# Score and key-major products of an attention kernel issued as four column tiles of TensorE

## What was changed

Each score and each keyed product was one matmul with 128 weight columns. It becomes four matmuls of 32 weight columns, each at its own column tile of the array and with its own 32 partitions of the same PSUM bank, over the same 512 moving columns. The semaphore is raised by the fourth. Everything else stays.

```diff
@@ pe_score
             wait(pe, s_rowmax, tile_no - back + 1)
-            nc.tensor.matmul(score_bank[bank][:], QS[0:STACK, par, head, t * P:(t + 1) * P],
-                             KS[0:STACK, par, head, :], start=True, stop=True).then_inc(s_score, 1)
+            for j in range(P // 32):
+                last = nc.tensor.matmul(score_bank[bank][32 * j:32 * j + 32, :],
+                                        QS[0:STACK, par, head, t * P + 32 * j:t * P + 32 * j + 32],
+                                        KS[0:STACK, par, head, :], start=True, stop=True, tile_position=(0, 32 * j))
+            last.then_inc(s_score, 1)
@@ pe_keyed
             wait(pe, s_exp, tile_no - 1)
-            nc.tensor.matmul(keyed_bank[i % 2][:], KS[0:FULL, par, head, t * P:(t + 1) * P],
-                             QS[0:FULL, par, head, :], start=True, stop=True).then_inc(s_keyed, 1)
+            for j in range(P // 32):
+                last = nc.tensor.matmul(keyed_bank[i % 2][32 * j:32 * j + 32, :],
+                                        KS[0:FULL, par, head, t * P + 32 * j:t * P + 32 * j + 32],
+                                        QS[0:FULL, par, head, :], start=True, stop=True, tile_position=(0, 32 * j))
+            last.then_inc(s_keyed, 1)
```

## The program it belongs to

```python
# x: (8, 512, 256); 16 heads of 16; LN = layer norm without scale and shift
def attn(x):                                   # x is already normed
    q, k, v = (x @ W.T for W in (Wq, Wk, Wv))  # split into 16 heads, rope on q and k by the batch's index
    s = einsum('bhqd,bhkd->bhqk', q, k) / sqrt(16)
    return einsum('bhqk,bhkd->bhqd', softmax(s), v)
def ffn(x):                                    # 4096 tokens, 8 experts, top 1 by x @ centroids.T
    e = argmax(x @ centroids.T)
    return sigmoid(x . centroids[e]) * expert_e(x) + (1 - sigmoid(...)) * x   # 256 -> 1024 -> 256
x = x + LN(attn(LN(x)))
x = x + LN(ffn(LN(x)))
```

## The kernel as it stood

| | |
|---|---|
| timed executions | 823.74 us median (823.71 to 825.29, 3 runs) |
| profiled execution | 825.24 us, span 823.5 us |
| PE busy | 789.6 us (96%), 4704 matmul records |
| PEld, DVE, ACT, POOL busy | 445.7 (54%), 586.7 (71%), 487.2 (59%), 333.9 us (41%) |
| L582 score | 512 records of 385 ns, 194.7 us busy |
| L589 keyed | 512 records of 382 ns, 194.1 us busy |
| L596 values | 992 records of 605 ns, 132.1 us busy |
| L1237 VectorE row maximum | 512 of 680 ns, 335.2 us busy |
| L1043 ScalarE exponential | 512 of 599 ns, 292.8 us busy |
| chain that ended last | PE 86%; L596 14%, L582 13%, L589 11% |
| granted TensorE clock, 60 to 540 us | 1.00 of full speed (2.4 GHz) |

### Profiler output for the unedited kernel

How to read it: one execution, slowest core, us unless ns; L and a number is a source line. 1 busy time by engine, 2 the same in 40 slices (tenths; PEclk the granted TensorE clock), 3 DMA queues, 4 the chain that set the end, 5 groups by cost and what they waited for, 6 DMA issues and landing times.

```text
span 823.5 us, 14470 instructions
## 1 busy us (share of the span) xinstructions
PE 789.6 (96%) x4704; PEld 445.7 (54%) x4704; DVE 586.7 (71%) x1400; ACT 487.2 (59%) x1104; POOL 333.9 (41%) x530
## 2 busy tenths in 40 slices
PE   7799999999999999999999998899999999999994
PEld 3433333333433433433433432399999998888893
DVE  2898888788878878878878789564787544446542
ACT  2376767777777777777777667644344434454341
POOL 3212214514514505505504402345565555557532
PEclk9999999999999999999999999999999999999997
DMA  4423123223223124124114135687666786666640
GB/s 145 117 67 111 36 82 92 79 84 97 77 75 108 60 80 115 60 76 128 54 46 123 61 134 209 231 351 234 228 225 222 283 336 232 224 234 211 240 144 4
DMA packets 62659, 117.64 MB, mean 143 GB/s; under 512 B 9775, under 2 KB 48435, under 8 KB 56051
## 3 DMA queue, kind: packets, MB, share of 16 engines
q1 hardware_dynamic: 57305, 102.02, 37.3%
q0 software_dynamic: 4992, 14.43, 5.0%
q10 hardware_dynamic: 288, 0.26, 0.1%
HBM read 78.54 MB, written 13.50 MB: 112 GB/s over the span
## 4 chain that ended last, share of the span: by engine, by line
PE 86%; DVE 6%; ACT 3%; issue 1%; SPq 1%; DMA 1%; POOL 0%; POOLq 0%; DVEq 0%; ACTq 0%
PE value_bank L596 14%; PE score_bank L582 13%; PE keyed_bank L589 11%; PE score_bank L823 8%; PE misc L833 8%; PE keyed_bank L823 7%; PE value_bank L833 7%; PE misc L535 6%; PE misc L544 3%; DVE row_max L1237 3%; ACT store L1043 2%; PE misc L554 2%; PE score_bank L813 1%; PE misc L530 1%; PE score_bank L930 1%
## 5 line engine op out<-in xcount | busy, mean ns | idle before, releaser
L1237 DVE TENSOR_REDUCE row_max<-score_bank 128x1 f32<-128x512 f32 x512 | 335.2, 680 | 76.6 <-PE score_bank L582 73.6
L1043 ACT ACTIVATE store<-keyed_bank 128x512 f32<-128x512 f32 x512 | 292.8, 599 | 135.7 <-PE keyed_bank L589 132.6
L582 PE MATMUL score_bank<-store 96*128 96x512 bf16 x512 | 194.7, 385 | 6.6 <-DVE row_max L1237 4.0
L589 PE MATMUL keyed_bank<-store 99*128 99x512 bf16 x512 | 194.1, 382 | 5.9 <-ACT store L1043 4.6
L582 PEld LDWEIGHTS score_bank<-store 96*128 96x128 bf16 x512 | 49.4, 97 | 156.2 <-DVE row_max L1237 115.7
L596 PE MATMUL value_bank<-store,values 128*32 128x512 f32 x992 | 132.1, 605 | 0.1
L589 PEld LDWEIGHTS keyed_bank<-store 99*128 99x128 bf16 x512 | 49.6, 98 | 90.0 <-ACT store L1043 61.1
L1095 ACT ACTIVATE store<-score_bank,wqkv_room 128x128 f32<-128x128 f32 x152 | 43.6, 376 | 63.2 <-PE score_bank L823 63.2
L1686 POOL TENSOR_TENSOR parts<-rest,parts 128x512 bf16<-128x512 f32 x32 | 37.0, 1158 | 102.6 <-ACT parts L1006 101.5
L833 PE MATMUL misc<-store 128*128 x304 | 68.8, 380 | 0.0
L1095 ACT ACTIVATE store<-keyed_bank,wqkv_room 128x128 f32<-128x128 f32 x128 | 36.4, 369 | 53.3 <-PE keyed_bank L823 53.3
(11 more groups left out here) (215 smaller groups left out, 1012.7 us busy)
## 6 DMA issues: line engine op xcount, KB each, us to landing
store<-w1t SPq DMA_DIRECT2D x26, 1024.0 KB, 6.3
store<-parts SPq DMA_DIRECT2D x190, 128.0 KB, 2.4
values<-w1t SPq DMA_DIRECT2D x13, 1024.0 KB, 4.9
store<-w2t SPq DMA_DIRECT2D x12, 1024.0 KB, 8.2
rows_dram<-rows SPq DMA_DIRECT2D x8, 1024.0 KB, 4.5
wqkv_room<-pack SPq DMA_DIRECT2D x39, 134.0 KB, 5.7
x_in<-x SPq DMA_DIRECT2D x8, 512.0 KB, 3.8
x_res<-x SPq DMA_DIRECT2D x8, 512.0 KB, 3.8
```

The costliest lines, as they stand in the source:

```text
L582: nc.tensor.matmul(score_bank[bank][:], QS[0:STACK, par, head, t * P:(t + 1) * P], KS[0:STACK, par, head, :], start=True, stop=True).then_ ...
L589: nc.tensor.matmul(keyed_bank[i % 2][:], KS[0:FULL, par, head, t * P:(t + 1) * P], QS[0:FULL, par, head, :], start=True, stop=True).then_i ...
L1043: nc.scalar.activation(probs[:, g % 2, j, c, :], keyed_bank[i % 2][:], ACT.Exp).then_inc(s_exp, 1)
L1237: nc.vector.reduce_max(row_max[:, k, i:i + 1], score_bank[score_place(i)[0]][:], AX).then_inc(s_rowmax, 1)
```

## A guess before measuring

TensorE was taken to set the attention's pace. About 50 more round trips at 0.24 us gave 12 us, exposed weight loads up to 9 more, about a third vanishing: +12 us, 836 us, range 823 to 863.

## Timing with the edit

New time over old: 1.0249, so slower.

The changed kernel takes 845.58 us (median of 3, 844.01 to 846.84) against 823.74 us: ratio 1.0249, 95% interval 1.0233 to 1.0265. It is slower by 21.8 us. (The two medians alone divide to 1.0265; over 13 later executions the kernel before had a median of 824.89 us, so some 21 us is the safer figure.) The profiled execution took 845.58 us, its span is 843.8 us, 20.3 us more than before.

What follows compares the result with a forecast made beforehand.

Steps and rivals of the forecast that it cites:

- The streaming work stays the same if four tiles run side by side: Score and keyed products on TensorE: four column tiles side by side stream as long as one matmul, 0.22 us per product.
- Issue shouldn't bind: Score and keyed products: issuing four tiled records at 0.04 us each needs 0.16 us, less than the product's 0.22 us.
- The much slower case: Split products: if weight load and matmul pairs can't issue steadily in 0.055 us, 0.01 us more on each of 4096 is 41 us.
- The value blocks lose their round trip of 0.24 us each: Value blocks now stand among tiled products, so each saves its 0.24 us change from full array to column tiles and back.
- Each full-array job costs the same 0.24 us, and a float32 weight load may be exposed, up to 9 us more: Some 180 full-array jobs each make a 0.24 us round trip; weight loads exposed behind changes add up to 9 us.
- About a third of the whole vanishes in steps where the keyed product waits for ScalarE: Attention steps: about a third of the added cost should vanish where the keyed product waits for ScalarE anyway.
- The way to the other side: Job steps have slack, value steps none: 124 x 0.24 us saved, half given back, about 810 us; faster overall 0.17.

## Afterwards

### Why the prediction had the direction and the mechanism right, and its size too small

The measured outcome, 21.8 us slower, has one main cause: TensorE pays at each change between the full array and column tiles, and the change moved the boundary between the two forms to where there are more and dearer changes. Before, only the value blocks and the experts' scores were in column tiles, 124 + 7 blocks. After, the products are column tiles as well and each of 175 full-array jobs between them (projections and transposes; 7 more stand ahead of the first keyed product) is an island. The number that shows it: with the projections issued as column tiles too, and all products still split, the kernel took 823.5 us instead of 845.6; with the projections tiled alone and no product split it took 844.2 us instead of 823.7.

Point by point:

1. **The streaming work stays the same if four tiles run side by side.** Right. From one product to the next it is 0.22 us before and after, so four matmuls of 32 columns over the same 512 columns run side by side.
2. **Issue shouldn't bind.** Right: four pairs of weight load and matmul go into 0.22 us through the whole attention, 0.055 us each. The much slower case that the prediction feared, 0.01 us more per matmul, did not come.
3. **The value blocks lose their round trip of 0.24 us each.** Right in the trace: 0.31 + 1.00 us became 0.22 + 0.86 us, 0.23 us less at each of the 88 value blocks with a product on both sides, 19.5 us in all. With a job of transposes ahead of the block (36 times) hardly anything is saved, 0.7 us in all, since the change only moved to the other side of the job.
4. **Each full-array job costs the same 0.24 us, and a float32 weight load may be exposed, up to 9 us more.** The number of jobs was right; the one price for all was a mis-sized term. A projection between products costs 0.30 us (0.32 + 1.06 us instead of 0.22 + 0.86), a job of four transposes 0.25 us, a single transpose with 16 weight columns 0.20 us. Jobs that stand alone among products number 139 and cost 36.5 us together, where 0.24 us each gives 33.4. So about 3 us of the up to 9 us came. Less 19.5 us at the value blocks, 0.8 us at the experts' scores and 0.7 us at jobs ahead of values, and with 1.7 us in the other stretches, that is the 17.2 us between the first and the last keyed product. That a weight load is exposed at a change fits the trace well. The way from the job on to the next product grew by 0.20 us for a projection, by 0.15 us for four transposes and by 0.09 us for the single transpose with 16 columns, and one weight load of each takes 0.19, 0.14 and 0.09 us. At that single transpose the load started 0.22 us ahead of its matmul before, under the product in front of it, and together with its matmul after. The 0.24 us held such a load already (a value block's takes 0.11 us, and the way out of the block cost 0.14), which is why so little came on top. No run changed the load alone.
5. **About a third of the whole vanishes in steps where the keyed product waits for ScalarE.** This step failed, and it made the forecast too small: 12 us and up to 9 more, less a third, are 8 to 14 us, and the prediction took 12. In the keyed products' steps hardly anything vanished, for their short stalls for ScalarE stand in other places. From a score to the next keyed product the kernel before took 0.26 us in the mean instead of 0.22 in 216 steps without a job (8 us in all, 10 after). Behind a single transpose it took 0.30 us, 0.27 after, 1 us in all 30 steps. Behind a projection it took 0.22 us, so the dearest steps had no stall to pay from. What did vanish are waits of another kind, of the transposes of the attention's output (30 jobs, ready only when ScalarE has written their input), some 4 us; and against that the transposes of the experts' scores waited about 1 us more, and other stretches took 1.7 us more. That 12 + 9 = 21 us, the most ahead of the discount, is so near to the measured 21.8 is chance: the dearer jobs gave about 3 us and not 9, and the lead-in in 6 gave 3.3.
6. **Not foreseen:** 3.3 us ahead of the first keyed product. In the profiled executions TensorE's granted clock fell to half (the 1.2 GHz level) at about 33 us in both; before it was back at the full 2.4 GHz within the stretch from 36 to 38 us, after within that from 42 to 44 us. Two projection jobs of the changed kernel fell into that time, with 2.00 and 1.77 us to the next product, where the same job took 1.06 us at the full clock right behind. By that the low clock made these two 1.7 us longer, an estimate of its part in the 3.3 us. Why it stayed low longer, and what the extra changes in the lead-in cost by themselves, no run here separates.
7. **The way to the other side, that the added changes hide and the removed ones pay (810 us),** did not come true: the projections' steps had no more slack than the value steps. From the score behind the job or block to the next keyed product the kernel before took 0.22 us in the mean behind a projection and 0.23 behind a value block, no stall to speak of in either.

The rival explanation was a cost of the splitting itself (more matmuls, or results that end later). Splitting the score alone, with half as many added matmuls, gave 886.9 us, more than splitting both; two tiles of 64, again with half as many, gave 868.0 us. Fewer split matmuls with more changes of form cost more, both times.

The Trainium skill's page "TensorEngine Tiling (Array Packing)", section "Key Properties", says that changing the tiling mode, and not just the tile, drains the engine. The traces agree that a change costs time: 0.09 to 0.11 us at the first of a pair and 0.09 to 0.20 us at the second, none from tile to tile within tiles of 32 (0.22 us from product to product), and a surcharge between 64 and 32 columns too (1.00 us for the value block against 0.86).

### What to carry to other kernels

Before splitting a matmul into column tiles, count the blocks of one form along TensorE's order of work, before and after: the price is per boundary, 0.20 to 0.30 us for a pair here, and splitting the most frequent work lost because rarer work of the other form stood between it at more places (175) than the tiled blocks it joined (131). Split everything between two neighbours or nothing, in one tile width; with the projections included the same edit came to 0.9986 of the kernel before, no loss but no gain to speak of. And discount a cost for slack only where the steps that pay it have the slack themselves: here the steps with projections had none, while splitting only every second product, which puts a change at every step, used up about 11 us of short stalls.

### What the runs showed of the hardware that was not expected

- Column tiles of 64 and of 32 columns don't mix freely: with products in tiles of 64 around value blocks in tiles of 32 the value block took 1.00 us and the way into it 0.31 to 0.33 us, as between full array and tiles, and the kernel was 22 us slower than with 32 everywhere.
- A full-array job among column tiles pays more or less by what it is. On top of 0.10 to 0.11 us ahead of it, from its start to the next tiled product it took 0.09 us more for a single transpose (0.11 became 0.21 us with 16 weight columns, 0.16 became 0.26 with 128), 0.15 us more for four transposes, and 0.20 us more for a float32 projection. A weight load of the 16-column transpose takes 0.09 us, one of the four transposes 0.14, one of a projection 0.19, so this second part goes with the job's own weight load.
- The clock fell early in the kernel, about 33 us in, after TensorE had been busy for 2.9 us of the five from 20 to 25 us and about 4 us of the five from 25 to 30, and stayed low for different times. In the stretch from 34 to 44 us (stretch, its length, PE busy and records, the other engines, granted clock, DMA share, GB/s) the kernel before and then the changed one have

```profile
34.00:44.00 10.00, 9.20 (x39) 5.38 (x39) 8.49 (x15) 3.47 (x6) 0.70 (x2) 0.87 0.21 56
```

```profile
34.00:44.00 10.00, 10.00 (x57) 4.61 (x61) 6.01 (x12) 1.56 (x3) 0.69 (x2) 0.54 0.17 55
```

  a mean of 0.87 against 0.54 of full speed. In the changed kernel a projection job took 2.00 us to the next product at the low clock and 1.06 us at the full one:

```profile
38.78 2.08 PE L544 MATMUL misc<-wqkv_room,normedT 128*128 128x256 f32 x4
40.78 1.04 PE L583 MATMUL score_bank<-store 96*32 96x512 bf16 x8
...
44.51 1.13 PE L544 MATMUL misc<-wqkv_room,normedT 128*128 128x256 f32 x4
45.57 0.40 PE L583 MATMUL score_bank<-store 96*32 96x512 bf16 x4
```

  From 45 us on both have the full clock through the attention, so this can only touch the 3.3 us at the start.
